# A decoder layer: stacked Q and K rows written by DMA in place of 0/1 products

## The chip, the cores and the metric

The kernel runs on one core of one Trainium2 chip. The metric is the device time of one execution in microseconds (us). A profiled execution has a time of its own, and a span: from its first to its last instruction.

## The reference, cut to what matters

A decoder layer in float32 over x of shape (4, 256, 256): layer norm and 16-head causal attention with head size 16, then a quantised product with a context, then a mixture of 32 experts of which 8 are taken. The change lies in the attention:

```python
Xn = layernorm(X) * ln_g + ln_b
Q = split_heads(Xn @ Wq + bq); K = split_heads(Xn @ Wk + bk); V = split_heads(Xn @ Wv + bv)
scores = einsum('bhqd,bhkd->bhqk', Q, K) / sqrt(16)      # causal mask, softmax over k
x = x + softmax(scores) @ V @ Wo + bo
```

## The kernel before

Each engine has its own instruction stream, written out by hand as a loop over `step`; semaphores tie the streams together. TensorE works in a rounded float32, so every exact value is carried as a high part (`h`) and a low part (`l`), and a product is the sum of hh, hl and lh.

**Units.** Q and K are projected in eight units of 128 rows (eight heads) by 512 columns (two batches). Units 0, 2, 4, 6 are Q and 1, 3, 5, 7 are K; units 0 to 3 hold batches 0 and 1, units 4 to 7 batches 2 and 3; 0, 1, 4, 5 serve the first four head pairs of their batches and the others the last four. For a unit, TensorE makes the product (`project`, in line 455), ScalarE rounds it into `ph` (line 740, in its `projected`), and VectorE writes what is left into `pl` (line 1204). Both tiles hold two units.

**Stacking.** A score product needs for each head 48 rows: for Q high, high, low, for K high, low, high, so that one product over 48 rows gives all three terms. Two heads stand in one tile, at partitions 0 and 64. `stack` makes this order by products with 0/1 matrices `R` (lines 904 and 905), four pairs of products per unit into PSUM, and `stack_evac` copies each result to `qst` or `kst` (lines 397 and 395 on ScalarE, for units 0 and 1 shared with VectorE). K's copy adds 1 to rows 48 and 49 of each head; Q's rows 48 and 49 are later overwritten with the negated row maximum, split in two, by four small DMAs per batch (line 582, waited for as `d_max`).

**Order of the steps.** Units 0 and 1 are done ahead of the loop. `UNITS` gives for units 2 to 7 the step of the projection and the two steps of the stacking. Steps 0 to 31 each make the scores of one head pair (`scores`, line 954, 64 rows at a time), whose row maxima VectorE reduces (lines 1350 and 1352). Eleven steps later (`LAG`) `scores_t` (line 975) makes the same scores transposed, now with the maximum subtracted by rows 48 and 49; ScalarE takes the exponential (line 791) and rounds it (line 797), GpSimd makes the rest (line 678), and three steps after that `attend` multiplies with the values. The projection of V (`values`), the layer norm of the rows and the quantising of the context (lines 660, 666 and 671 on GpSimd) lie between these. From step 48 the experts follow, and their products (line 455 again) fill the second half.

**SyncE's queue** issues, in this order: the first loads, the context `cw`, the four maximum DMAs of batch 0, the first two groups of expert weights (into `wstage`, which lies over `ph`), the maximum DMAs of batches 1 to 3, and all that the experts load later. It is in order: a DMA behind a waiting one waits too.

Of the kernel before, what the change touches and what calls it, by code (L numbers as in the profile page):

```python
# [52 lines left out]
AV_LAG = 3  # L53


UNITS = {2: (0, 1, 1), 3: (1, 2, 3), 4: (4, 5, 6), 5: (6, 7, 8), 6: (8, 9, 9), 7: (10, 11, 11)}
PROJECT, STACK0, STACK1 = range(3)
VALUES_AT = (0, 1, 2, 3, 5, 7, 9, 11)
LATE_ROWS = {1: 2, 2: 3}
CTX_MAX = {0: 0, 1: 1, 2: 2, 3: 3}  # L60
# [50 lines left out]
def decoder_layer(nc, consts, x, ctx_2048, ln_g, ln_b, Wq, bq, Wk, bk, Wv, bv, Wo, bo,  # L111
# [104 lines left out]
    with ExitStack() as ctx:  # L216
# [10 lines left out]
        d_const, d_par, d_bias, d_ctx, d_rw = (sem(n) for n in ("d_const", "d_par", "d_bias", "d_ctx", "d_rw"))  # L227
        d_x = [sem(f"d_x{b}") for b in range(NB)]
        d_w = [sem(f"d_w{i}") for i in range(4)]
        d_max = [sem(f"d_max{b}") for b in range(NB)]  # L230
        d_wst = [sem(f"d_wst{i}") for i in range(2)]
        d_wb = [sem(f"d_wb{i}") for i in range(2)]
# [15 lines left out]
        def bs(b):  # L248
            return slice(b * S, (b + 1) * S)

        def unit_of(step, phase):

            return next((u for u, steps in UNITS.items() if steps[phase] == step), None)

        def values_of(step):

# [29 lines left out]
        def load_routing(sp, r):  # L286

            n, buf, h = r % GROUPS, r % 2, r // GROUPS
            for c in range(CH):
                lo = c * P  # L290
                while lo < (c + 1) * P:
# [4 lines left out]
                                 .partition_broadcast(hi - lo)).then_inc(d_wb[buf], 16)  # L296
                    lo = hi

        WB_DMAS = 6
        WST_DMAS = 5  # L300

# [70 lines left out]

            return 2 + u % 2

        def stack_bank(u, lp):
            return (0, 1, 4, 5)[lp] if u < 2 else 4 + lp % 2

        def stacked_by_act(u, lp):

            return 2 * u + lp // 2 + 1 if u < 2 else 4 * (u - 1) + lp + 1  # L380

        def stack_evac(eng, u, which_eng, lps):


            half, which, mt = u // 4, u % 2, u % 4 // 2
            dst = kst if which else qst
            for lp in lps:
                k = 4 * u + lp
                eng.wait_ge(g["rp"], k + 1)
                o = dst[:, 4 * mt + lp, half * HALF:(half + 1) * HALF]  # L390
                i = ps[:, stack_bank(u, lp), :]
                one = cst[:, C_ONE * P:C_ONE * P + 1]
                if which_eng == 0:
                    if which:
                        ins = eng.activation(o, i, ACT.Identity, bias=one)
                    else:
                        ins = eng.activation(o, i, ACT.Copy)
                    ins.then_inc(g["rev"], 1)
                else:
                    if which:  # L400
                        ins = eng.tensor_scalar(o, i, one, None, ALU.add)
                    else:
                        ins = eng.tensor_copy(o, i)
                    ins.then_inc(g["rev2"], 1)
# [153 lines left out]
        @block.sync  # L558
        def _(sp):
            def load_rows(b):  # L560
                sp.dma_start(xs[:, 2 * b:2 * b + 2, :], x[b].rearrange("(t p) d -> p t d", p=P)).then_inc(d_x[b], 16)

            def load_weight(i, w):
                sp.dma_start(wraw[:, i], w.rearrange("(t p) n -> p t n", p=P)).then_inc(d_w[i], 16)

            load_rows(0)
            load_rows(1)
            load_weight(0, Wq)
            load_weight(1, Wk)
            load_rows(2)  # L570
            load_rows(3)
            load_weight(2, Wv)
            load_weight(3, Wo)
            sp.wait_ge(g["wqk"], 2)
            sp.dma_start(cw[:, :, :], ctx_2048.rearrange("e (a p) k -> p (e a) k", p=P)).then_inc(d_ctx, 16)

            for b in range(NB):
                sp.wait_ge(g["mnl"], b + 1)
                for a in range(2):
                    for j in range(2):  # L580
                        r0 = ROWS * a + MAXROW + j
                        sp.dma_start(qst[r0:r0 + 1, :, bs(b)].bitcast(F32),
                                     mneg[a:NH:2, j, :].bitcast(F32)).then_inc(d_max[b], 16)
                if b == 0:
                    sp.wait_ge(g["wlo"], 2)
                    sp.wait_ge(g["rp"], 32)
                    sp.wait_ge(g["csb"], NB)
                    for par_g in range(2):
                        load_group(sp, par_g, par_g)

            sp.wait_ge(g["t_ready"], NB * NPAIR)

            def store_routing(h):
# [12 lines left out]
            for r in range(2, ROUNDS):  # L606
                sp.wait_ge(g["ghi"], 3 * (r - 1))
                sp.wait_ge(g["glo"], 3 * (r - 1))
                load_group(sp, r % GROUPS, r % 2)
                if r == GROUPS:  # L610
                    store_routing(1)
                sp.wait_ge(g["tmul"], CH * (r - 1))
                load_routing(sp, r)
                if r == ROUNDS - 2:
                    for b in range(NB // 2):
                        store_rows(b)
            for b in range(NB // 2, NB):
                store_rows(b)
            sp.wait_ge(d_out, 16 * NB)
# [97 lines left out]
        def _(act):  # L717
# [16 lines left out]
            def projected(u):  # L734

                which, mt = u % 2, u % 4 // 2
                act.wait_ge(g["pj"], u + 1)
                if u >= 2:
                    act.wait_ge(g["rp"], 4 * (u - 1))
                act.activation(ph[:, u % 2], ps[:, project_bank(u), :], ACT.Identity,  # L740
                               bias=par[:, 4 + 2 * which + mt:5 + 2 * which + mt]).then_inc(g["phh"], 1)

# [22 lines left out]
            for step in range(STEPS):  # L765
                if step % 8 == 0 and 1 <= step // 8 <= NB:
                    b = step // 8 - 1
                    act.wait_ge(g["mtp"], b + 1)
                    if b:
                        act.wait_ge(d_max[b - 1], 64)  # L770
                    act.activation(mneg[:, 0, :], ps[0:NH, M1, 0:S], ACT.Copy, scale=-1.0
                                   ).then_inc(g["mng"], 1)
                u = unit_of(step, PROJECT)
                if u is not None:
                    projected(u)
                for i in range(2):
                    u = unit_of(step, STACK0 + i)
                    if u is not None:
                        stack_evac(act, u, 0, (2 * i, 2 * i + 1))
                if step in LATE_ROWS:  # L780
                    rows_hi(LATE_ROWS[step])
                for i in (2, 1, 0):
# [4 lines left out]
                if 0 <= m < NB * NPAIR:  # L787
# [3 lines left out]
                    act.activation(pt[:, m % 2], TB[:, :, P:512], ACT.Exp, scale=DH ** -0.5).then_inc(g["e_ready"], 1)  # L791
                    act.wait_ge(g["e_ready"], m + 1)
                    if m == 2:
                        act.wait_ge(g["rp"], 32)
                    if m >= 3:
                        act.wait_ge(g["av_ready"], m - 2)
                    act.activation(pth[m % 3][:, :], pt[:, m % 2], ACT.Copy).then_inc(g["ph16"], 1)  # L797
# [48 lines left out]
        def _(pe):  # L846
# [45 lines left out]
            def stack(u, lps):  # L892
# [6 lines left out]
                for lp in lps:  # L899
                    if u == 1:  # L900
                        pe.wait_ge(g["rev" if lp % 2 == 0 else "rev2"], lp // 2 + 1)
                    elif u >= 2 and (u > 2 or lp >= 2):
                        pe.wait_ge(g["rev"], stacked_by_act(u, lp) - 2)
                    pe.matmul(ps[:, stack_bank(u, lp), :], R[:, lp, 2 * which], ph[:, u % 2], start=True, stop=False)  # L904
                    pe.matmul(ps[:, stack_bank(u, lp), :], R[:, lp, 2 * which + 1], pl[:, u % 2], start=False,  # L905
                              stop=True).then_inc(g["rp"], 1)

            def values(t):
# [31 lines left out]
            def scores(n):  # L940

                b, hp = n // NPAIR, n % NPAIR
                if n == 0:
                    pe.wait_ge(g["rev2"], 4)
                if n in (0, 4, 16, 20):
                    last = {0: 1, 4: 3, 16: 5, 20: 7}[n]
                    pe.wait_ge(g["rev"], stacked_by_act(last, 3))
                if n:
                    pe.wait_ge(g["s_max"], 2 * n)
                for a in range(2):  # L950
                    rs = slice(ROWS * a, ROWS * (a + 1))
                    for qt in range(2):
                        c0 = b * S + qt * P
                        pe.matmul(SB[:, a, qt * S:(qt + 1) * S], qst[rs, hp, c0:c0 + P], kst[rs, hp, bs(b)],  # L954
# [7 lines left out]
            def scores_t(m):  # L962
# [3 lines left out]
                    pe.wait_ge(d_max[b], 64)  # L966
                if m == 0:
                    pe.wait_ge(g["pll"], 8)
                if m:
                    pe.wait_ge(g["e_ready"], m)  # L970
                for a in range(2):
                    rs = slice(ROWS * a, ROWS * (a + 1))
                    for half in range(2):
                        c0 = b * S + (1 - half) * P
                        pe.matmul(TB[:, a, half * S:(half + 1) * S], kst[rs, hp, c0:c0 + P], qst[rs, hp, bs(b)],  # L975
# [7 lines left out]
            def attend(m):  # L983
# [6 lines left out]
                if m == 0:  # L990
                    pe.wait_ge(g["rev"], stacked_by_act(7, 3))
# [27 lines left out]
            for step in range(STEPS):  # L1019
# [11 lines left out]
                u = unit_of(step, PROJECT)  # L1031
                if u is not None:
                    project(u)
                for i in range(2):
                    u = unit_of(step, STACK0 + i)
                    if u is not None:
                        stack(u, (2 * i, 2 * i + 1))
# [113 lines left out]
        def _(dve):  # L1151
# [193 lines left out]
            for step in range(STEPS):  # L1345
# [17 lines left out]
                u = unit_of(step, PROJECT)  # L1363
                if u is not None:
                    projected(u)
                if step == 0:
# [59 lines left out]
```

## Time and profile before

| | us |
|---|---|
| median of 3 runs (398.36 to 400.81) | 399.28 |
| time of the profiled execution | 398.41 |
| its span | 396.6 |
| busy: PE, POOL, DVE, ACT | 340.1, 280.5, 219.5, 209.9 |

PE is TensorE, POOL is GpSimd, DVE is VectorE, ACT is ScalarE, SP is SyncE; an engine's name with a q is its instruction queue. Busy times are sums over the whole span. What holds the end back is read from the chain of waits and from the timelines of single stretches.

### The profile page before, as it was taken

The page shows a single profiled execution, that of the slowest core. Times are in us where ns is not written, and L with a number is a line of the kernel's source. Part 1 is how long each engine was busy: PE and PEld are TensorE (multiplying, and loading weights), DVE is VectorE, ACT ScalarE, POOL GpSimd, SP SyncE. Part 2 cuts the span into 40 slices and gives each one's busy share as a digit, 9 for nine tenths or more (in the row PEclk, how much of TensorE's full clock was granted, in tenths as well). Part 3 has the DMA queues.
Part 4 walks back from the last instruction along what each step waited for, and adds up shares of the span by engine and source line. Part 5 has one row for each costly group of instructions (what it writes and reads, how often), then busy time and mean ns, then how long its engine had stood idle before and what let it go on. Part 6 is the DMA issues. An engine that isn't in the chain of part 4 may idle for free.

```text
span 396.6 us, 5796 instructions
## 1 busy us (share of the span) xinstructions
PE 340.1 (86%) x2037; PEld 266.0 (67%) x2037; DVE 219.5 (55%) x441; ACT 209.9 (53%) x340; POOL 280.5 (71%) x225
## 2 busy tenths in 40 slices
PE   2499798799989485394999898989999999999995
PEld 1377566466657274373887686868888888888883
DVE  4778566355785556715645754734445544445433
ACT  1347576688777776405545434644545545354331
POOL 4453749978789795972695977749968877887730
PEclk9999999789988777577899999999999999999999
DMA  6500000180000000004664456427753666546101
GB/s 224 170 0 2 1 2 3 37 206 2 5 2 4 2 2 0 0 2 144 171 170 129 132 139 198 129 72 205 196 161 106 165 169 198 148 145 189 52 0 53
DMA packets 53052, 37.05 MB, mean 93 GB/s; under 512 B 36024, under 2 KB 46688, under 8 KB 53024
## 3 DMA queue, kind: packets, MB, share of 16 engines
q1 hardware_dynamic: 52528, 35.93, 32.0%
q10 hardware_dynamic: 496, 0.76, 0.6%
q8 instruction: 16, 0.26, 0.3%
q14 instruction: 12, 0.10, 0.1%
HBM read 35.36 MB, written 1.18 MB: 92 GB/s over the span
## 4 chain that ended last, share of the span: by engine, by line
PE 67%; POOL 11%; DVE 8%; ACT 8%; issue 3%; DMA 2%; SPq 0%; POOLq 0%; DVEq 0%; ACTq 0%
PE ps L455 52%; POOL ptl L678 3%; PE ps L954 2%; DMA wraw<-in_L_attn_Wk 2%; ACT pt L791 2%; PE ps L975 2%; PE ps L1126 2%; DVE hl L554 2%; PE ps L904 2%; PE ps L958 1%; PE ps L978 1%; POOL vr L319 1%; PE ps L905 1%; POOL gl L352 1%; DVE zf L1183 1%
## 5 line engine op out<-in xcount | busy, mean ns | idle before, releaser
L352 POOL TENSOR_TENSOR gl<-wstage,gh 128x768 fp32r<-128x768 f32 x48 | 88.7, 1852 | 20.4 <-ACT gh L439 20.4
L365 POOL TENSOR_TENSOR tg<-sg,wb 128x512 f32<-128x512 f32 x48 | 70.2, 1462 | 27.1 <-ACT sg L425 25.3
L455 PE MATMUL ps<-zth,gh 128*128 128x512 f32 x192 | 77.5, 403 | 0.7 <-ACT sg L425 0.7
L554 DVE TENSOR_TENSOR hl<-hf,hh 128x512 fp32r<-128x512 f32 x48 | 53.1, 1105 | 42.4 <-ACT hh L429 42.4
L455 PE MATMUL ps<-ztl,gh 128*128 128x512 f32 x192 | 76.1, 397 | 0.0
L455 PE MATMUL ps<-zth,gl 128*128 128x512 f32 x192 | 76.0, 396 | 0.0
L429 ACT ACTIVATE hh<-hf 128x512 fp32r<-128x512 f32 x48 | 30.2, 630 | 70.9 <-DVE hf L550 70.9
L550 DVE TENSOR_TENSOR hf<-ps,tg 128x512 f32<-128x512 f32 x48 | 33.2, 691 | 57.2 <-POOL tg L365 55.8
L678 POOL TENSOR_TENSOR ptl<-pt,pth 128x768 f16<-128x768 f32 x32 | 52.8, 1652 | 10.1 <-ACT pth L797 9.8
L439 ACT ACTIVATE gh<-wstage 128x768 fp32r<-128x768 f32 x48 | 39.9, 839 | 20.8 <-PE ps L455 12.5
L455 PEld LDWEIGHTS ps<-zth,gh 128*128 128x128 f32 x192 | 37.0, 193 | 8.8 <-ACT sg L425 1.1
L455 PEld LDWEIGHTS ps<-zth,gl 128*128 128x128 f32 x192 | 36.9, 192 | 8.0
L455 PEld LDWEIGHTS ps<-ztl,gh 128*128 128x128 f32 x192 | 37.1, 193 | 7.4
L455 PE MATMUL ps<-hh,gh 128*128 128x512 f32 x96 | 37.9, 394 | 3.9 <-DVE hl L554 3.9
L455 PE MATMUL ps<-hh,gl 128*128 128x512 f32 x96 | 37.4, 390 | 0.0
L455 PE MATMUL ps<-hl,gh 128*128 128x512 f32 x96 | 37.4, 389 | 0.0
L791 ACT ACTIVATE pt<-ps 128x768 f32<-128x768 f32 x32 | 25.8, 807 | 14.3 <-PE ps L978 11.3
L425 ACT ACTIVATE sg<-ps 128x512 f32<-128x512 f32 x48 | 28.2, 587 | 0.9 <-PE ps L455 0.6
L797 ACT ACTIVATE pth<-pt 128x768 f16<-128x768 f32 x32 | 27.0, 844 | 1.0
L329 POOL TENSOR_TENSOR rstd<-rs_in,cst 128x2 f32<-128x2 f32 x12 | 8.5, 706 | 24.6 <-DVE nmr L1168 15.2
L455 PEld LDWEIGHTS ps<-hh,gh 128*128 128x128 f32 x96 | 18.0, 188 | 9.6 <-issue 4.2
L1350 DVE TENSOR_REDUCE mx<-ps 128x2 f32<-128x256 f32 x32 | 13.3, 417 | 18.9 <-PE ps L958 18.7
(153 smaller groups left out, 631.3 us busy)
## 6 DMA issues: line engine op xcount, KB each, us to landing
wstage<-in_L_ffn_w_gate SPq DMA_DIRECT2D x32, 192.0 KB, 3.7
wstage<-in_L_ffn_w_up SPq DMA_DIRECT2D x32, 192.0 KB, 4.3
wstage<-in_L_ffn_w_down SPq DMA_DIRECT2D x16, 384.0 KB, 5.0
wb<-routing_t SPq DMA_DIRECT2D x32, 192.0 KB, 3.0
wb<-routing_t SPq DMA_DIRECT2D x32, 128.0 KB, 2.9
wb<-routing_t SPq DMA_DIRECT2D x32, 64.0 KB, 2.8
xs<-in_x SPq DMA_DIRECT2D x4, 256.0 KB, 6.4
cw<-in_ctx SPq DMA_DIRECT2D x1, 1024.0 KB, 5.6
```

The source lines that it names most:

```text
L352: pool.tensor_tensor(gl[:, r % 2, part], wstage[:, r % 2, part], gh[:, r % 2, part].bitcast(F32), ALU.subtract).then_inc(g["glo"], 1)
L365: pool.tensor_tensor(tg[:, q % 2], sg[:, q % 2], wb[:, r % 2, c], ALU.mult).then_inc(g["tmul"], 1)
L425: act.activation(sg[:, q % 2], ps[:, q % 2, :], ACT.Silu).then_inc(g["silu"], 1)
L429: act.activation(hh[:, q % 3], hf[:, q % 2], ACT.Copy).then_inc(g["hhi"], 1)
L439: act.activation(gh[:, r % 2, part], wstage[:, r % 2, part], ACT.Copy).then_inc(g["ghi"], 1)
L455: mm = pe.matmul(dst, a, b, start=first and k == 0 and j == 0, stop=last and k == n - 1 and j == 2, skip_group_check=True)
L550: dve.tensor_tensor(hf[:, q % 2], ps[:, 2 + q % 2, :], tg[:, q % 2], ALU.mult).then_inc(g["hmul"], 1)
L554: dve.tensor_tensor(hl[:, q % 3], hf[:, q % 2], hh[:, q % 3].bitcast(F32), ALU.subtract).then_inc(g["hlo"], 1)
L678: pool.tensor_tensor(ptl[m % 3][:, :], pt[:, m % 2], pth[m % 3][:, :], ALU.subtract).then_inc(g["pl16"], 1)
L791: act.activation(pt[:, m % 2], TB[:, :, P:512], ACT.Exp, scale=DH ** -0.5).then_inc(g["e_ready"], 1)
L797: act.activation(pth[m % 3][:, :], pt[:, m % 2], ACT.Copy).then_inc(g["ph16"], 1)
L1350: dve.tensor_reduce(mx[:, b, 0, 2 * hp:2 * hp + 2], SB[:, :, 0:P], AX.X, ALU.max).then_inc(g["s_max"], 1)
```

## The change

Units 0 and 1 stay as they are. For units 2 to 7 `stack` and its evacuations are gone. In their place SyncE issues 24 DMAs per unit, each of which copies the 16 rows of one head's high or low part, 512 columns of 4 bytes, from `ph` or `pl` to its place in `qst` or `kst`. Six more DMAs carry the rows of ones of K to where no unit with ScalarE's added 1 writes them. Units 4 to 7 are projected at steps 4, 5, 6 and 7 instead of 4, 6, 8 and 10. The copies stand in SyncE's queue ahead of the maximum DMAs of batch 0. Since rows 50 to 63 are no longer written, `scores` reads 48 rows and `scores_t` 50.

The core of the diff:

```diff
-UNITS = {2: (0, 1, 1), 3: (1, 2, 3), 4: (4, 5, 6), 5: (6, 7, 8), 6: (8, 9, 9), 7: (10, 11, 11)}
-PROJECT, STACK0, STACK1 = range(3)
+PROJECT_AT = {2: 0, 3: 1, 4: 4, 5: 5, 6: 6, 7: 7}
...
+        def stack_rows(sp, u):
+
+            half, which, mt = u // 4, u % 2, u % 4 // 2
+            dst = kst if which else qst
+            copies = (ph, pl, ph) if which else (ph, ph, pl)
+            sp.wait_ge(g["phh"], u + 1)
+            sp.wait_ge(g["pll"], u + 1)
+            for a in range(2):
+                for i, src in enumerate(copies):
+                    r0 = ROWS * a + i * DH
+                    for lp in range(HB):
+                        s0 = 2 * DH * lp + DH * a
+                        sp.dma_start(dst[r0:r0 + DH, HB * mt + lp, half * HALF:(half + 1) * HALF].bitcast(F32),
+                                     src[s0:s0 + DH, u % 2].bitcast(F32)).then_inc(d_stack[u], 16)
...
+            for u in (2, 3):
+                stack_rows(sp, u)
+            sp.wait_ge(g["rev"], 4)
+            sp.wait_ge(g["rev2"], 4)
+            for a in range(2):
+                r = slice(ROWS * a + MAXROW, ROWS * a + MAXROW + 2)
+                for lo, half in ((HB, 0), (0, 1), (HB, 1)):
+                    sp.dma_start(kst[r, lo:lo + HB, half * HALF:(half + 1) * HALF].bitcast(F32),
+                                 kst[r, 0:HB, 0:HALF].bitcast(F32)).then_inc(d_one, 16)
+            for u in range(4, 8):
+                stack_rows(sp, u)
 
             for b in range(NB):
                 sp.wait_ge(g["mnl"], b + 1)
...
-                    sp.wait_ge(g["rp"], 32)
+                    for u in range(2, 8):
+                        sp.wait_ge(d_stack[u], 16 * STACK_DMAS)
...
-                if u >= 2:
+                if u in (2, 3):
                     act.wait_ge(g["rp"], 4 * (u - 1))
+                if u >= 4:
+                    act.wait_ge(d_stack[u - 2], 16 * STACK_DMAS)
...
-                if n in (0, 4, 16, 20):
-                    last = {0: 1, 4: 3, 16: 5, 20: 7}[n]
-                    pe.wait_ge(g["rev"], stacked_by_act(last, 3))
+                if n in (4, 16, 20):
+                    u = {4: 2, 16: 4, 20: 6}[n]
+                    pe.wait_ge(d_stack[u], 16 * STACK_DMAS)
+                    pe.wait_ge(d_stack[u + 1], 16 * STACK_DMAS)
...
-                    rs = slice(ROWS * a, ROWS * (a + 1))
+                    rs = slice(ROWS * a, ROWS * a + MAXROW)
```

On SyncE's queue, from the context's load on, there stood before the maximum DMAs of batch 0 (`qst<-mneg`) and then the experts' weights; the brackets name the semaphores that a row waits for:

```order
7 L575 DMA cw<-in_ctx 128x8x256 [waits s_wqk]
8 L582 DMA qst<-mneg 1x8x256 [waits s_mnl]
9 L582 DMA qst<-mneg 1x8x256 x3
10 L279 DMA wstage<-in_L_ffn_w_gate 128x4x96 [waits s_csb,s_rp,s_wlo]
11 L279 DMA wstage<-in_L_ffn_w_gate 128x4x96
12 L279 DMA wstage<-in_L_ffn_w_up 128x4x96 x2
```

Now, on the same queue, the last of the six units' copies (unit 7) and what follows it; units 2 to 6 stand ahead of it in the same manner:

```order
37 L312 DMA kst<-ph 16x512 [waits s_pll,s_phh]
38 L312 DMA kst<-ph 16x512 x3
39 L312 DMA kst<-pl 16x512 x4
40 L312 DMA kst<-ph 16x512 x8
41 L312 DMA kst<-pl 16x512 x4
42 L312 DMA kst<-ph 16x512 x4
43 L606 DMA qst<-mneg 1x8x256 [waits s_mnl]
44 L606 DMA qst<-mneg 1x8x256 x3
45 L280 DMA wstage<-in_L_ffn_w_gate 128x4x96 [waits d_stack5,d_stack6,d_stack4,d_stack7,d_stack3,s_csb,d_stack2,s_wlo]
```

So 150 DMAs have come between the context's load and the maximum DMAs of batch 0.

On ScalarE, from the rounding of unit 4 (step 4) to the first maximum (`mneg`, step 8), there stood before the roundings `ph`, the evacuations of `qst` and `kst`, and parts of the values (`vs`):

```order
35 L740 ACTIVATE ph<-ps,par 128x512 [waits s_rp,s_pj]
36 L313 ACTIVATE vs<-vr 128x16x16 [waits s_vsub] x2
37 L397 ACTIVATE qst<-ps 128x512 [waits s_rp] x2
38 L313 ACTIVATE vs<-vr 128x16x16 [waits s_vsub]
39 L313 ACTIVATE vs<-vf 128x16x16 [waits s_vev]
40 L740 ACTIVATE ph<-ps,par 128x512 [waits s_rp,s_pj]
41 L397 ACTIVATE qst<-ps 128x512 [waits s_rp] x2
42 L313 ACTIVATE vs<-vr 128x16x16 [waits s_vsub]
43 L395 ACTIVATE kst<-ps,cst 128x512 [waits s_rp] x2
44 L313 ACTIVATE vs<-vr 128x16x16 [waits s_vsub]
45 L313 ACTIVATE vs<-vf 128x16x16 [waits s_vev]
46 L771 ACTIVATE mneg<-ps 16x256 [waits s_mtp]
```

Now, in the same stretch:

```order
32 L767 ACTIVATE ph<-ps,par 128x512 [waits d_stack2,s_pj]
33 L330 ACTIVATE vs<-vr 128x16x16 [waits s_vsub] x2
34 L767 ACTIVATE ph<-ps,par 128x512 [waits d_stack3,s_pj]
35 L330 ACTIVATE vs<-vr 128x16x16 [waits s_vsub]
36 L330 ACTIVATE vs<-vf 128x16x16 [waits s_vev]
37 L767 ACTIVATE ph<-ps,par 128x512 [waits d_stack4,s_pj]
38 L330 ACTIVATE vs<-vr 128x16x16 [waits s_vsub]
39 L767 ACTIVATE ph<-ps,par 128x512 [waits d_stack5,s_pj]
40 L330 ACTIVATE vs<-vr 128x16x16 [waits s_vsub]
41 L330 ACTIVATE vs<-vf 128x16x16 [waits s_vev]
42 L798 ACTIVATE mneg<-ps 16x256 [waits s_mtp]
```

The evacuations are gone, all four roundings stand ahead of the first maximum, and each waits for the copies of the unit two before it.

## Rows read from the trace of the kernel before

**Rows 1.** The page's part 4: the chain that ended last, by engine, by line.

```profile
PE 67%; POOL 11%; DVE 8%; ACT 8%; issue 3%; DMA 2%; SPq 0%; POOLq 0%; DVEq 0%; ACTq 0%
PE ps L455 52%; POOL ptl L678 3%; PE ps L954 2%; DMA wraw<-in_L_attn_Wk 2%; ACT pt L791 2%; PE ps L975 2%; PE ps L1126 2%; DVE hl L554 2%; PE ps L904 2%; PE ps L958 1%; PE ps L978 1%; POOL vr L319 1%; PE ps L905 1%; POOL gl L352 1%; DVE zf L1183 1%
```

**Rows 2.** The chain in order of time, 44 to 76 us: start, us, what.

```profile
44.83 0.76 DVE pl L1204
45.63 0.50 PE ps L904
...
58.67 0.61 ACT qst L397
59.41 0.47 PE ps L904
...
71.90 1.23 POOL cq L671
73.13 1.60 POOL ptl L678
74.73 0.64 POOL vr L319
75.72 0.80 ACT pt L791
```

**Rows 3.** Groups by line between 25 and 68.4 us.

```profile
L904 PE MATMUL ps<-ph,R 128*128 128x512 f32 x24 | 10.3, 429 | 2.2 <-DVE pl L1204 1.1 <-ACT qst L397 0.7 <-ACT kst L395 0.4
L905 PE MATMUL ps<-pl,R 128*128 128x512 f32 x24 | 9.4, 393 | 0.0
L395 ACT ACTIVATE kst<-ps,cst 128x512 fp32r<-128x512 f32 x12 | 7.6, 681 | 1.9 <-PE ps L905 1.9
L397 ACT ACTIVATE qst<-ps 128x512 fp32r<-128x512 f32 x12 | 6.5, 594 | 0.9 <-PE ps L905 0.8
L1204 DVE SCALAR_TENSOR_TENSOR pl<-ps,par,ph 128x512 fp32r<-128x512 f32 x6 | 4.5, 750 | 3.2 <-ACT ph L740 3.2
L740 ACT ACTIVATE ph<-ps,par 128x512 fp32r<-128x512 f32 x6 | 4.1, 685 | 6.8 <-PE ps L455 6.8
```

**Rows 4.** TensorE's timeline: start, us, line, operation, idle time before it.

```profile
40.98 0.51 PE L954 MATMUL ps<-kst,qst 64*128 64x256 f32 x4 [1.63 <-ACT kst L395]
41.67 0.50 PE L455 MATMUL ps<-zth,wh 128*128 128x512 f32 x1
...
42.93 0.40 PE L455 MATMUL ps<-zth,wl 128*128 128x512 f32 x1
...
52.43 0.28 PE L455 MATMUL ps<-wh,zth 128*128 128x256 f32 x1
52.55 0.28 PE L455 MATMUL ps<-wl,zth 128*128 128x256 f32 x1
...
68.44 0.51 PE L975 MATMUL ps<-qst,kst 64*128 64x256 f32 x4
```

**Rows 5.** VectorE's timeline: the low part of unit 2.

```profile
28.34 0.75 DVE L1204 SCALAR_TENSOR_TENSOR pl<-ps,par,ph 128x512 fp32r<-128x512 f32 x1 [0.32 <-ACT ph L740]
```

**Rows 6.** SyncE's timeline: start, us from the first issue's start to the last's end.

```profile
56.37 2.85 SPq L582 DMA_DIRECT2D qst<-mneg  x4
...
179.40 0.35 SPq L596 DMA_DIRECT2D routing_t<-wT_sb  x1
181.09 6.25 SPq L294 DMA_DIRECT2D wb<-routing_t  x12
```

**Rows 7.** ScalarE's queue: two of the small loads at the start.

```profile
1.75 0.26 ACTq L720 DMA_DIRECT2D prow<-in_L_attn_ln_b  x1
2.04 0.27 ACTq L720 DMA_DIRECT2D prow<-in_L_attn_bq  x1
```

**Rows 8.** Line 294's 96 DMAs: from the issue's start to landing.

```profile
DMA to landing us min/median/max: 2.4/2.8/4.4
```

**Rows 9.** Busy time in stretches, with granted clock, DMA share and rate.

```profile
68.40:76.00 7.60, 5.63 (x49) 3.06 (x48) 3.49 (x7) 4.93 (x10) 7.60 (x8) 0.93 0.00 0
76.00:86.00 10.00, 9.23 (x90) 6.23 (x90) 3.96 (x9) 7.47 (x11) 7.89 (x6) 0.71 0.85 213
```

More of the change, by code:

```diff
@@ L229, in decoder_layer @@
         d_w = [sem(f"d_w{i}") for i in range(4)]
+        d_stack = [sem(f"d_stack{u}") for u in range(8)]
+        d_one = sem("d_one")
         d_max = [sem(f"d_max{b}") for b in range(NB)]
@@ L249, in bs, with unit_of @@
             return slice(b * S, (b + 1) * S)
-        def unit_of(step, phase):
-            return next((u for u, steps in UNITS.items() if steps[phase] == step), None)
+        def unit_of(step):
+            return next((u for u, at in PROJECT_AT.items() if at == step), None)
         def values_of(step):
@@ L297, in load_routing @@
                     lo = hi
+        def stack_rows(sp, u):
[11 more added lines that the diff above has]
+                                     src[s0:s0 + DH, u % 2].bitcast(F32)).then_inc(d_stack[u], 16)
+        STACK_DMAS = 2 * 3 * HB
         WB_DMAS = 6
@@ L373, in project_bank, with stack_bank @@
             return 2 + u % 2
[L375 to L380, printed above, removed]
+        def stack_bank(lp):
+            return (0, 1, 4, 5)[lp]
         def stack_evac(eng, u, which_eng, lps):
@@ L390, in stack_evac @@
                 o = dst[:, 4 * mt + lp, half * HALF:(half + 1) * HALF]
-                i = ps[:, stack_bank(u, lp), :]
+                i = ps[:, stack_bank(lp), :]
                 one = cst[:, C_ONE * P:C_ONE * P + 1]
@@ L772, in _ @@
                                    ).then_inc(g["mng"], 1)
-                u = unit_of(step, PROJECT)
+                u = unit_of(step)
                 if u is not None:
                     projected(u)
[L776 to L779, printed above, removed]
                 if step in LATE_ROWS:
@@ L793, in _ @@
                     if m == 2:
-                        act.wait_ge(g["rp"], 32)
+                        act.wait_ge(g["rp"], 8)
                     if m >= 3:
@@ L901, in stack @@
                         pe.wait_ge(g["rev" if lp % 2 == 0 else "rev2"], lp // 2 + 1)
[L902 to L905, printed above, removed]
+                    pe.matmul(ps[:, stack_bank(lp), :], R[:, lp, 2 * which], ph[:, u % 2], start=True, stop=False)
+                    pe.matmul(ps[:, stack_bank(lp), :], R[:, lp, 2 * which + 1], pl[:, u % 2], start=False,
                               stop=True).then_inc(g["rp"], 1)
@@ L943, in scores @@
                 if n == 0:
+                    pe.wait_ge(g["rev"], 4)
                     pe.wait_ge(g["rev2"], 4)
-                if n in (0, 4, 16, 20):
-                    last = {0: 1, 4: 3, 16: 5, 20: 7}[n]
-                    pe.wait_ge(g["rev"], stacked_by_act(last, 3))
+                if n in (4, 16, 20):
+                    u = {4: 2, 16: 4, 20: 6}[n]
+                    pe.wait_ge(d_stack[u], 16 * STACK_DMAS)
+                    pe.wait_ge(d_stack[u + 1], 16 * STACK_DMAS)
                 if n:
@@ L968, in scores_t @@
                     pe.wait_ge(g["pll"], 8)
+                    pe.wait_ge(d_one, 16 * 6)
                 if m:
@@ L971, in scores_t @@
                 for a in range(2):
-                    rs = slice(ROWS * a, ROWS * (a + 1))
+                    rs = slice(ROWS * a, ROWS * a + MAXROW + 2)
                     for half in range(2):
@@ L1030, in _ @@
                     scores(step)
-                u = unit_of(step, PROJECT)
+                u = unit_of(step)
                 if u is not None:
                     project(u)
[L1034 to L1037, printed above, removed]
                 if step in LATE_ROWS:
@@ L1362, in _ @@
                     collect_heads(m // HB)
-                u = unit_of(step, PROJECT)
+                u = unit_of(step)
                 if u is not None:
```

2 lines of the change are left out of this document (removed).

## The prediction

> **What bounds the kernel now.** I read the page's chain of waits first. More than half of the span is the experts' products in line 455 [rows 1]; the change does not touch them, and they end later by as much as attention ends later. The removed stacking is 3% of the span on that chain (2% for L904, 1% for L905) [rows 1]. Then I read the chain in order of time, up to the softmax. Stacking is on it: it goes from the low part of a unit to L904, and later from an evacuation `qst` to L904 [rows 2]. From 71.9 us on it runs through GpSimd, whose context work (`cq`) holds the first softmax remainder `ptl` until 73.13 us, and the third exponential starts only at 75.72 us [rows 2]. The first transposed scores stand at 68.44 us [rows 4]. This point, step 11, is my marker: it needs the row maxima of batch 0 in `qst`, and everything after it in attention follows in a fixed order. What the change is worth is by how much it moves this marker, less what the stretch behind it can give back.
>
> **What it removes.** In this stretch 24 pairs of 0/1 products, 10.3 + 9.4 us of TensorE, and 12 + 12 evacuations, 7.6 + 6.5 us of ScalarE [rows 3]. Not all of it is path: the waits that L904 itself caused sum to 2.2 us [rows 3], and TensorE stood idle 1.63 us for one evacuation at step 4 [rows 4]. If nothing came in its place, the marker could move forward by the products of units 4 to 7, which stand between step 4 and the marker: 16 pairs at 19.7/24 = 0.82 us are 13.1 us of records, and since these overlap I take half, 6.6 us. The score products with 48 and 50 rows instead of 64 I cost at nothing: four products of 64 rows and 256 columns take 0.51 us [rows 4], and products of 128 rows with the same 256 columns start 0.12 us apart [rows 4], so the columns set the pace and not the rows. Bounds from these two: 0.13 against 0.12 us on some 256 products, 2.6 us either way if rows mattered.
>
> **What it adds: SyncE's queue.** Six units with 24 DMAs, and six for the ones. They are issued one by one, ahead of the maximum DMAs that the marker needs. The price of one issue, `d`, decides. No row shows a copy of 16 rows from SBUF to SBUF. The nearest: 0.35 us for `routing_t`, 32 rows of the same 2 KB out of SBUF, standing alone; 6.25/12 = 0.52 us apart for `wb`, 32 to 96 such rows, in a run; 2.85/4 = 0.71 us apart for `qst<-mneg`, the only copy within SBUF, but of another shape (eight partitions into one) [rows 6]; and 0.26 us for a load of two short rows on ScalarE's queue [rows 7]. I take 0.45 us, between the one that stands alone and the run, since these copies have the rows of `routing_t` and are issued in a run. For the bounds I keep 0.29 us (2.04 - 1.75, from one start to the next of those loads [rows 7]) and 0.71 us.
>
> The Trainium skill speaks against this reckoning in one place: by DMA: Bandwidth & Descriptors, "Issuing engines are not separate DMA queues", the time on the sequencer that starts a DMA is usually small relative to the DMA itself. By that rule the copies would cost what their bytes cost, and the marker would not be late; it is the third rival below. The rows just named do not agree with it for transfers of this size: the issue alone takes 0.26 to 0.71 us.
>
> **The sum for the marker, step by step.**
> 1. Unit 2's low part ends at 28.34 + 0.75 = 29.1 us [rows 5]; nothing ahead of it changes. From there SyncE issues units 2 and 3 without a break: 48 d = 21.6 us, until 50.7.
> 2. Step 4's scores now wait for both units on TensorE; before they started at 40.98 us [rows 4]. The shortest landing in the trace is 2.4 us from the issue's start [rows 8], so 1.95 us after its end: 52.7 us. Behind this wait on TensorE stand unit 4's projection and all later steps, and through them ScalarE, VectorE and SyncE.
> 3. Unit 4: from the start of the scores to the end of the projection 42.93 + 0.40 - 40.98 = 2.35 us [rows 4], then 0.69 us for `ph` and 0.75 us for `pl` [rows 3], 3.9 us with the gaps. So SyncE can go on at 56.6 us. The six DMAs for the ones fit in the 5.9 us that it waits here (1.7 us at 0.29 each, 4.3 at 0.71); without this cover they would be added.
> 4. Units 4 to 7: 96 d = 43.2 us, until 99.8. ScalarE rounds units 6 and 7 only when the copies of units 4 and 5 have landed, which is one unit (10.8 us) ahead of need, so SyncE stays busy. VectorE waits behind each rounding, and so do the maxima of steps 7 and 8; they are in by some 86 us (unit 5's copies land at 80.2, then its rounding and two steps), long before SyncE comes to them.
> 5. The four maximum DMAs of batch 0 stand behind all this: 2.85 us [rows 6], until 102.7, and 2.4 - 0.71 = 1.7 us to landing: 104.4 us.
>
> In general the marker comes at 39.6 + 144 d. It was at 68.44 us, so it is **36 us late**.
>
> **What is given back.** GpSimd's context work, which held the third exponential, is done during the wait, except one `cq` in step 12. From marker to third exponential were 75.72 - 68.44 = 7.3 us. Without a queue on GpSimd the rounding and the first `ptl` set it: transposed scores 0.9, exponential and rounding 1.6, `ptl` 1.6, gap 0.2, together 4.3 us, at the higher clock. But TensorE will have stood mostly idle, and the granted clock after the idle at 73 to 76 us fell from 0.93 to 0.71 on average, between its levels of 2.4 and 1.2 GHz [rows 9]; I take 2 us of the 3. After that, attention and the experts have the order that they had. The first expert weights come behind the marker DMAs too, but are used only in step 43, so I cost that at nothing; if the cover were gone it would be their transfer, some 10 us [rows 9]. The copies' bytes, 144 times 32 KB or 4.7 MB, are 22 us at the 213 GB/s that this trace shows [rows 9], spread over 65 us of issue: hidden.
>
> Sum: 398.4 + 36 - 2 = **432 us**, made against the profiled execution, which lies 0.9 us under the median of 399.28; I leave the number as it is.
>
> **The rivals.**
> - *The price of `qst<-mneg`.* It is the only row of a copy within SBUF. With d = 0.71 the marker comes at 141.8 us, 73.4 us late: 398.4 + 73.4 - 2 = 470 us. Against it: its shape, eight partitions into one, is unlike any of these copies.
> - *Cheap issues.* With d = 0.29, the price of the small loads, the marker comes at 81.4 us: 398.4 + 13 - 2 = 409 us. Against it: every other row of SyncE is dearer.
> - *Not slower: the issue is not what a run of DMAs costs.* If only the bytes count, 22 us over 144 copies are d = 0.154 and the marker is free of SyncE at 61.8 us; then the engines set it, at best 6.6 us earlier than before, so the kernel ends at 392 us. It decides at d = 0.21: there 39.6 + 144 d is 70.4, and with the 2 us given back the time is that of before. For it speaks that the stacking was on the chain; against it, that no issue in the trace is below 0.26 us.
> - *The copies as such are slow.* Each reads 16 partitions and writes 16. Where four partitions' worth of lanes serve each copy, transfers in a row would set the pace rather than issues. No row shows such a copy alone, so I can bound it only by `wb`'s pace, 0.52 us: 442 us, inside my range.
>
> On the last point the Trainium skill gives a figure: by SBUF — State Buffer, "Door 1: The DMA port swizzle", 16 neighbouring partitions reach 4 of 16 ports, measured there at 104 GB/s. An estimate from that page is 0.32 us for each copy of 32 KB; with it as the pace the marker would come at 85.7 us and the kernel end at 414 us. No row here shows it.
>
> **How the numbers follow.** My forecast, d between 0.39 and 0.52 (the marker at 95.8 to 114.5 us, the time at 424 to 442 us), gets 0.50; the price of `qst<-mneg` or near it, d up to 0.71, gets 0.27; issues at 0.29 to 0.39 us (409 to 424 us) get 0.16; not slower 0.05, of which 0.03 for faster by over 1%; dearer than 0.71 gets 0.02. Differences within 1% could hardly be told from none in this kernel. The range from 412 to 470 leaves out the not slower case, the cheapest issues and the dearest. All cases but one lie above 403 us, so slower has 0.95.
>
> **What would show it.** In the changed profile: SyncE's queue busy with copies almost without a break from 29 to about 100 us, except some 6 us after unit 3; 24 issues of a unit in 10.8 us; TensorE idle before the scores of step 4 until 52.7 us, released by a DMA; ScalarE waiting in front of the roundings of units 6 and 7 for DMAs; the first transposed scores at 104 us, released by the maximum DMAs; and from there to the end the same length as before within some 2 us. It is wrong if the issues run closer than 0.39 or wider than 0.52 us apart, if transfers queue up so that landings come several us after the issue, if the clock stays low for longer than it did, or if the marker is late and the end is not.

## The result and the profile after

| | before | after |
|---|---|---|
| median of 4 runs each, us | 400.0 | 473.53 (472.78 to 473.83) |
| time of the profiled execution, us | 398.41 | 473.28 |
| its span, us | 396.6 | 471.5 |
| first transposed scores (the marker), us | 68.44 | 132.43 |
| from there to the span's end, us | 328.2 | 339.1 |

The kernel takes 1.184 times as long (95% interval 1.180 to 1.189). The prediction was 432 us with a range to 470. The sign held, and so did the mechanism of the larger part: the marker waits for SyncE's queue. The size did not. The marker is 64.0 us late where 36 were forecast, and the stretch behind it is 10.9 us longer where 2 us were to come back. The two sum to the 74.9 us by which the spans differ.

Part 4 of the page after, the chain that ended last by engine and by line; it answers to [rows 1]:

```profile
PE 57%; SPq 19%; POOL 8%; DVE 5%; ACT 5%; issue 3%; DMA 2%; POOLq 0%; DVEq 0%; ACTq 0%
PE ps L468 43%; SPq L312 18%; POOL ptl L703 4%; PE ps L977 2%; PE ps L999 2%; PE ps L981 2%; PE ps L1002 2%; DMA wraw<-in_L_attn_Wk 2%; PE ps L1144 1%; PE ps L1021 1%; DVE hl L567 1%; POOL gl L369 1%; DVE xs L1308 1%; POOL zs L356 1%; POOL rstd L346 1%
```

SyncE's queue had 0% of the chain before and has 19% now, of which 18 points are line 312, the copies (SPq is its queue). The experts' products are line 468 now.

SyncE's queue after: start, us from the first issue's start to the last's end, number of issues behind the x. It answers to [rows 6].

```profile
29.50 5.79 SPq L312 DMA_DIRECT2D qst<-ph  x8
35.33 2.50 SPq L312 DMA_DIRECT2D qst<-pl  x4
...
60.68 4.09 SPq L596 DMA_DIRECT2D kst<-kst  x6
67.26 4.99 SPq L312 DMA_DIRECT2D qst<-ph  x8
...
128.38 2.73 SPq L606 DMA_DIRECT2D qst<-mneg  x4
```

But for the first eight, eight copies take some 5.0 us (4.99 here) and four 2.5. One issue is 0.59 us (the next fence) and the next starts some 0.04 us later, so a copy costs 0.63 us. From 67.26 us to the maximum DMAs at 128.38 are 61.1 us for 96 copies, 0.637 each, with nothing between them.

The 96 copies from `ph`, and the landing of all copies of line 312 (ns of one issue as least/median/most, start of the first and the last in us; landing in us, from the issue's start):

```profile
L312 SPq DMA_DIRECT2D qst<-ph x48: 535/589/1197, 29.5 to 110.1; - x48
L312 SPq DMA_DIRECT2D kst<-ph x48: 528/589/591, 45.5 to 127.7; - x48
...
DMA to landing us min/median/max: 1.9/2.0/2.9
```

TensorE's timeline after: the scores of step 4 and the marker, with the idle time ahead of each in brackets. They answer to [rows 4].

```profile
62.02 0.80 PE L977 MATMUL ps<-kst,qst 48*128 48x256 f32 x4 [24.77 <-DMA kst<-ph]
...
132.43 0.80 PE L999 MATMUL ps<-qst,kst 50*128 50x256 f32 x4 [19.49 <-DMA qst<-mneg]
```

Both waits end with a DMA, as predicted, but 9.3 and 28 us later than the sum had them.

Stretches behind the marker, after: stretch, its length, busy time (count) of PE, PEld (TensorE's loading of weights), DVE, ACT and POOL, granted clock, DMA share, GB/s.

```profile
132.40:148.00 15.60, 15.57 (x103) 9.51 (x104) 5.38 (x11) 9.17 (x13) 9.58 (x7) 0.50 0.55 138
148.00:164.00 16.00, 16.00 (x132) 11.41 (x130) 5.66 (x13) 10.08 (x14) 7.70 (x7) 0.50 0.06 17
164.00:178.00 14.00, 14.00 (x121) 9.96 (x119) 7.75 (x17) 8.23 (x12) 8.09 (x7) 0.63 0.01 2
178.00:190.00 12.00, 9.61 (x122) 6.49 (x122) 9.11 (x27) 9.12 (x14) 9.56 (x9) 1.00 0.02 3
```

For more than 31 us behind the marker TensorE never pauses and yet is granted 0.50, its lower level, 1.2 GHz. The same part of the work ran before at 0.93, 0.71 [rows 9] and then 1.00 (the first fence of the next section). TensorE sets the pace here: in the first three stretches it is busy 45.57 of 45.6 us, and VectorE, ScalarE and GpSimd at most 63% of any of them.

### The profile page after: what moved, and what is told of

Same layout as the page of the kernel before. It is cut to its first block, busy times and chain, and to the rows that moved or that the text cites. A ratio compares the mean times of both kernels' runs of the same rounds, so it can differ in the third digit from the quotient of the medians.

```text
span 471.5 us, 5824 instructions
## 1 busy us (share of the span) xinstructions
PE 344.6 (73%) x1989; PEld 268.8 (57%) x1989; DVE 222.7 (47%) x441; ACT 197.4 (42%) x316; POOL 280.3 (59%) x225
## 4 chain that ended last, share of the span: by engine, by line
PE 57%; SPq 19%; POOL 8%; DVE 5%; ACT 5%; issue 3%; DMA 2%; POOLq 0%; DVEq 0%; ACTq 0%
PE ps L468 43%; SPq L312 18%; POOL ptl L703 4%; PE ps L977 2%; PE ps L999 2%; PE ps L981 2%; PE ps L1002 2%; DMA wraw<-in_L_attn_Wk 2%; PE ps L1144 1%; PE ps L1021 1%; DVE hl L567 1%; POOL gl L369 1%; DVE xs L1308 1%; POOL zs L356 1%; POOL rstd L346 1%
## 5 line engine op out<-in xcount | busy, mean ns | idle before, releaser
L977 PE MATMUL ps<-kst,qst 48*128 48x256 f32 x128 | 21.5, 423 | 31.5 <-DMA kst<-ph 24.8
L814 ACT ACTIVATE pt<-ps 128x768 f32<-128x768 f32 x32 | 25.9, 809 | 43.5 <-PE ps L1002 40.4
L999 PE MATMUL ps<-qst,kst 50*128 50x256 f32 x128 | 20.9, 413 | 23.2 <-DMA qst<-mneg 19.5
L977 PEld LDWEIGHTS ps<-kst,qst 48*128 48x128 f32 x128 | 13.4, 254 | 40.9 <-issue 29.4
L336 POOL TENSOR_TENSOR vr<-vf,vs 128x256 f32<-128x256 f32 x8 | 5.6, 694 | 45.5 <-ACT vs L330 45.5
```

## The experiments

The theory after the result had two parts. **Issue:** a copy within SBUF occupies the queue that starts it for 0.63 us, and 144 of them make the marker late. **Rows:** reading 48 and 50 rows leaves the clock at its lower level for longer and costs the rest. Rivals: the transfers pace the copies, not the issues; the bytes of the copies matter, wherever they stand; the shape of `qst<-mneg` made it dear, so its agreement with the copies is chance; the tail's loss comes from the late marker and not from the rows. The tail is the stretch from the marker to the span's end. Each ratio is against the kernel before, timed anew beside the run: 399.05 us, and 399.46 us for the last three runs.

### Only the rows

```diff
 # the kernel before; scores, and then scores_t
-                    rs = slice(ROWS * a, ROWS * (a + 1))
+                    rs = slice(ROWS * a, ROWS * a + MAXROW)
...
-                    rs = slice(ROWS * a, ROWS * (a + 1))
+                    rs = slice(ROWS * a, ROWS * a + MAXROW + 2)
```

> The kernel before, with its products for stacking, in which only the score products are cut: 48 rows in scores and 50 in the transposed scores instead of 64. Theory (rows): the score products with fewer rows keep TensorE's granted clock low for longer, and this is what made the stretch behind the marker 11 us longer in the changed kernel instead of 2 us shorter. Then this kernel reaches its first transposed scores at 68.4 us as before, the clock falls at about 75 us as before and does not come back at 82 us but some tens of us later, and the time is 408 to 414 us. Rival (idle): the clock stayed low in the changed kernel because TensorE had stood idle for so long. Then the rows are free here and the time is that of before, 400 us within 2.

409.33 us (407.83 to 413.3), ratio 1.028 (1.021 to 1.034). Its marker is at 68.2 us, 0.2 us before that of the kernel before, so all of the loss lies behind it. Stretches of the kernel before, columns as above:

```profile
76.00:86.00 10.00, 9.23 (x90) 6.23 (x90) 3.96 (x9) 7.47 (x11) 7.89 (x6) 0.71 0.85 213
86.00:97.00 11.00, 10.54 (x134) 7.11 (x134) 6.85 (x15) 9.50 (x14) 9.04 (x8) 1.00 0.09 27
97.00:108.00 11.00, 10.66 (x133) 7.97 (x132) 7.70 (x18) 8.44 (x12) 8.74 (x9) 1.00 0.02 4
```

The same stretches with 48 and 50 rows:

```profile
76.00:86.00 10.00, 9.74 (x74) 6.60 (x75) 2.46 (x6) 6.39 (x10) 6.81 (x6) 0.50 0.85 223
86.00:97.00 11.00, 11.00 (x95) 8.06 (x94) 4.82 (x11) 6.79 (x10) 6.17 (x6) 0.50 0.06 18
97.00:108.00 11.00, 11.00 (x83) 7.49 (x84) 4.70 (x10) 5.59 (x7) 6.74 (x6) 0.50 0.00 0
```

Its first four transposed products on TensorE's timeline:

```profile
68.19 0.51 PE L975 MATMUL ps<-qst,kst 50*128 50x256 f32 x4
```

Ahead of 76 us the two are alike (0.93 [rows 9] and 0.89 granted from 68.4 us on), and behind it both fall. With 64 rows the clock is back by 86 us; with 48 and 50 TensorE goes on at 0.50 through 108 us, busy without a pause, and gets through 178 products from 86 to 108 us instead of 267. A product itself is not slower: four of 50 rows take 0.51 us at the higher clock, as four of 64 did [rows 4]. The rows are worth about 10 us here, and only by way of the clock.

### The change, with 64 rows

Rows 48 to 63 of units 2 to 7 are zeroed by 12 DMAs at the start; the ones, which belong into rows 48 and 49 of K, go behind them and ahead of the copies.

```diff
 # the kernel after
+            for dst in (qst, kst):
+                for a in range(2):
+                    r = slice(ROWS * a + MAXROW, ROWS * (a + 1))
+                    for lo, half in ((HB, 0), (0, 1), (HB, 1)):
+                        sp.dma_start(dst[r, lo:lo + HB, half * HALF:(half + 1) * HALF].bitcast(F32),
+                                     zeros_bf[r, :].bitcast(F32).unsqueeze(1).to_broadcast([DH, HB, HALF])
+                                     ).then_inc(d_zero, 16)
...
-                    rs = slice(ROWS * a, ROWS * a + MAXROW)
+                    rs = slice(ROWS * a, ROWS * (a + 1))
```

> The changed kernel with 64 rows in all score products again; rows 48 to 63 of units 2 to 7 are zeroed by 12 DMAs early on SyncE's queue, in time in which it had nothing to do, and the six DMAs for the ones come before the copies. The copies and their number are the same, so the marker stays at 132 us within 2. Theory (rows): the clock comes back within some 10 us after the marker, and the time falls from 473.5 to 460 to 465 us. Rival (idle): the clock stays low as long as it did and the time stays at 473.5 within 2.

468.07 us (467.75 to 468.61), ratio 1.173 (1.170 to 1.177): less than after, but above the 460 to 465 us expected. SyncE's queue:

```profile
12.74 5.75 SPq L595 DMA_DIRECT2D qst<-zeros_bf  x6
18.54 6.34 SPq L595 DMA_DIRECT2D kst<-zeros_bf  x6
31.47 4.04 SPq L604 DMA_DIRECT2D kst<-kst  x6
35.62 5.01 SPq L313 DMA_DIRECT2D qst<-ph  x8
```

TensorE at the marker:

```profile
137.96 0.80 PE L1011 MATMUL ps<-qst,kst 64*128 64x256 f32 x4 [19.48 <-DMA qst<-mneg]
```

The stretches behind it, columns as above:

```profile
137.90:152.00 14.10, 14.04 (x89) 8.32 (x90) 4.09 (x8) 8.66 (x12) 8.38 (x6) 0.51 0.43 113
152.00:168.00 16.00, 15.33 (x203) 10.56 (x201) 10.63 (x23) 13.73 (x20) 12.70 (x11) 1.00 0.22 53
```

The zeros landed so late that the ones, which wait for them, start at 31.47 us and the copies at 35.62 us, 6.1 us later than after. So the marker is 5.5 us later, and that is what the expectation missed. From the marker to the end are 466.8 - 138.0 = 328.8 us, 10.3 less than after and 0.6 more than before. The clock is back at 1.00 some 14 us behind the marker; in after it stood at 0.50 for 31.6 us and at 0.63 for the 14 us that followed. Marker late and tail long are thus two separate losses: here the marker is as late as ever and the tail has its old length. That refutes the rival that the late marker made the tail long.

### The price of an issue, by itself

Groups of four DMAs at the end of the kernel before, each group waiting for the one ahead of it; the added work is in its time (428.12 us, one run).

```diff
+            for c in cs:
+                sp.dma_start(dst[0:16, c], src[16:32, c]).then_inc(d_probe, 16)
+            sp.wait_ge(d_probe, 64)
+            for c in cs:
+                sp.dma_start(probe_dram[0:16, c], src[16:32, c]).then_inc(d_probe, 16)
...
```

> The kernel before, and behind its last output eight groups of four DMAs on SyncE's queue, with a wait for landing after each group: 16 rows of 2 KB from SBUF to SBUF (the shape of the copies), the same to DRAM, the same from DRAM, 32 rows and 128 rows of 2 KB within SBUF, 16 rows of 512 bytes, 8 rows of 1 KB and 2 rows of 512 bytes within SBUF. Its time is longer by what is added, some 35 us, and says nothing. Theory (issue): a copy within SBUF is dear to issue whatever its size, so 16 rows of 2 KB and of 512 bytes take the same 0.59 us each, 2 rows hardly less, and the same shape to or from DRAM takes 0.35 to 0.45 us. Rival (transfer): the queue waits for the transfer of 16 partitions; then the quarter of the bytes takes clearly less, 0.35 us or under, and 128 rows take more.

SyncE's queue: 16 rows of 2 KB within SBUF, the same to DRAM, from DRAM, 32 rows within SBUF, 128 rows, 16 rows of 512 B, 8 of 1 KB, 2 of 512 B:

```profile
396.73 2.48 SPq L626 DMA_DIRECT2D zs<-xs  x4
400.62 1.73 SPq L629 DMA_DIRECT2D probe_t<-xs  x4
403.61 1.69 SPq L632 DMA_DIRECT2D zs<-probe_t  x4
406.75 2.42 SPq L635 DMA_DIRECT2D zs<-xs  x4
410.62 2.47 SPq L638 DMA_DIRECT2D zs<-xs  x4
415.04 2.45 SPq L641 DMA_DIRECT2D zs<-xs  x4
418.69 2.69 SPq L644 DMA_DIRECT2D zs<-xs  x4
422.55 2.40 SPq L647 DMA_DIRECT2D zs<-xs  x4
```

Within SBUF four issues take 2.40 to 2.69 us, from 2 rows of 512 B to 128 rows of 2 KB, 256 times the bytes. With DRAM at one end they take 1.69 and 1.73. So within SBUF neither size nor number of rows sets the price, and for the same 16 rows of 2 KB it hangs on whether both ends lie in SBUF. Other shapes to or from DRAM were not tried; `wb`, from DRAM, had gone out 0.52 us apart [rows 6]. So `qst<-mneg` [rows 6] was the right kin of the copies, and `routing_t` and `wb`, which go to and from DRAM, were not.

### Two queues

ScalarE issues the copies of every second head, right behind its rounding of the unit, and SyncE the others.

```diff
 # the kernel after
-        def stack_rows(sp, u):
+        def stack_rows(sp, u, heads_of=(0,)):
...
-            for a in range(2):
+            for a in heads_of:
...
+                    stack_rows(act, u, (1,))
```

> The changed kernel with each unit's 24 copies issued from two queues: the 12 of each pair's first head by SyncE as now, the 12 of the second head by ScalarE right after its rounding of the unit. Theory (issue): each queue pays 0.63 us per copy for itself, so a unit takes 7.6 us plus some 1.5 us for the next rounding, which now stands behind the copies on ScalarE; the scores of step 4 start at about 48 us instead of 62 and the marker comes at 93 to 98 us instead of 132; with a stretch behind it as long as now the time is 436 us (432 to 442). Rival (transfer): the pace is that of the DMA engines or of the 16 partitions, so both queues together bring no more copies per us, and the time stays within 5 us of 473.5.

449.48 us (448.49 to 451.12), ratio 1.126 (1.122 to 1.130). SyncE's queue:

```profile
92.35 2.50 SPq L312 DMA_DIRECT2D kst<-pl  x4
...
99.24 2.73 SPq L606 DMA_DIRECT2D qst<-mneg  x4
```

ScalarE's queue beside it, and the value part (`vs`) behind the copies:

```profile
92.64 2.54 ACTq L312 DMA_DIRECT2D kst<-pl  x4
...
97.78 0.43 ACT L330 ACTIVATE vs<-vr 128x256 bf16<-128x256 f32 x1 [8.74 <-issue]
```

GpSimd's next step (`vr`), and VectorE's context work (`cm`):

```profile
98.60 0.66 POOL L336 TENSOR_TENSOR vr<-vf,vs 128x256 f32<-128x256 f32 x1 [8.38 <-ACT vs L330]
100.29 0.87 DVE L528 TENSOR_SCALAR cm<-cw 128x512 uint32<-128x512 uint32 x1 [1.08 <-POOL cw L685]
```

TensorE's next scores, and the marker:

```profile
103.33 0.80 PE L978 MATMUL ps<-kst,qst 48*128 48x256 f32 x4 [7.51 <-DVE mx L1371]
...
108.33 0.80 PE L1000 MATMUL ps<-qst,kst 50*128 50x256 f32 x4
```

Each queue keeps its own pace, SyncE 0.63 and ScalarE 0.64 us, side by side, and a copy still lands 2.0 us after its issue starts. So two copies go in the time of one, and the transfers do not set the pace: that rival is out. The marker comes 24.1 us earlier than after, but 10 us later than the latest expected (98 us), and the time is 7 us above the highest (442 us). No DMA is the reason. The maximum DMAs start at 99.24 us and would be in by some 102. TensorE waits instead for VectorE's maxima, these stand behind `cm`, `cm` waits for GpSimd, and GpSimd for the value part `vs`, which ScalarE could start only when its 12 issues were out, at 97.78 us. The issue time had moved onto an engine with work of its own.

### Two units behind the maximum DMAs

The copies of units 6 and 7 stand behind the maximum DMAs of batch 0, the first weights behind those of batch 1.

```diff
 # the kernel after, SyncE
-            for u in range(4, 8):
+            for u in (4, 5):
                 stack_rows(sp, u)
...
+                    for u in (6, 7):
+                        stack_rows(sp, u)
+                if b == 1:
```

> The changed kernel with the copies of units 6 and 7 moved on SyncE's queue from before the maximum DMAs of batch 0 to behind them, and the first expert weights from behind those of batch 0 to behind those of batch 1. All copies are still made, 48 and 50 rows as in the changed kernel. Theory (queue): the marker waits for what stands ahead of the maximum DMAs and for nothing else. Copies of unit 5 land at 100 us, the rounding of unit 7, two steps and the maximum DMAs follow, so the marker comes at 108 to 113 us instead of 132. The copies of units 6 and 7 then last until 139 us and are needed at step 20, nine steps of 3.1 us behind the marker, also at 137 to 141 us, so they are mostly hidden; the maximum DMAs of batch 1 behind them take back some 5 us. Time 453 to 461 us. Rival (volume): attention waits for the copies as a whole wherever they stand, step 20 then waits as long as step 11 did, and the time stays within 5 us of 473.5.

459.04 us (457.74 to 461.16), ratio 1.152 (1.147 to 1.156). The number of copies is the same and the ratio 0.033 lower than that of the change, some 13 us; so what they cost hangs on where they stand in the queue, and not on their number or bytes alone. SyncE's queue:

```profile
104.68 2.73 SPq L606 DMA_DIRECT2D qst<-mneg  x4
...
137.01 2.48 SPq L312 DMA_DIRECT2D kst<-ph  x4
139.54 2.72 SPq L606 DMA_DIRECT2D qst<-mneg  x4
```

TensorE at the first scores that need the maxima of batch 1:

```profile
143.58 0.80 PE L1002 MATMUL ps<-qst,kst 50*128 50x256 f32 x4 [3.47 <-DMA qst<-mneg]
```

The marker is at 113.0 us, 19.4 us earlier; from there to the end it is 346.4 us, 7.3 longer than after. Part of that is read off: the second half of the copies now holds up the maxima of batch 1, and TensorE stands 3.47 us for them. What made up the rest was not separated.

### Weights later, alone

The control for the next kernel: in the kernel before, the first weights are loaded behind the maximum DMAs of batch 1.

```diff
-                if b == 0:
+                if b == 1:
```

> The kernel before with one change as a control: the first expert weights are loaded behind the maximum DMAs of batch 1 instead of batch 0. They are used only from step 43 on, so both theories expect the time of before, within 2 us.

399.32 us in 12 runs (397.11 to 401.47), ratio 1.001 (0.9985 to 1.0035): no difference.

### Copies only where the queue has time

64 rows; units 2, 3, 6 and 7 stacked by products, only units 4 and 5 by copies, from tiles of their own, with the maximum DMAs of batch 0 between the two units; units 5, 6, 7 projected at steps 5, 6, 8; weights as in the control.

```diff
 # the kernel before
+COPIED = (4, 5)
...
+            stack_rows(sp, 4)
...
+                    stack_rows(sp, 5)
+                if b == 1:
```

> The kernel before with 64 rows, in which only units 4 and 5 are copied by DMA, since their rows are needed at step 16 and no earlier: unit 4's copies ahead of the maximum DMAs of batch 0 (from 46 to 61 us, and these DMAs are ready at 56 and needed by 66), unit 5's behind them (64 to 79 us, step 16 is at 80), each from roundings of their own place so that no rounding waits for a copy; rows 48 to 63 zeroed early, first expert weights behind the maximum DMAs of batch 1, units 5, 6 and 7 projected at steps 5, 6 and 8. Theory (hidden): 0.63 us per copy costs nothing where SyncE has nothing else to do and nobody waits; TensorE loses 16 products (3.7 us at their pace) and ScalarE 8 evacuations (5.1 us) in steps 5 to 8, the marker comes 2 to 5 us earlier, at 63 to 66 us, and the time is 393 to 398 us. Rival (cover): GpSimd's context work holds the first softmax remainder until 73 us anyway, so an earlier marker brings nothing and the time is that of the control with the weights loaded later, within 1.5 us. Second rival: the maximum DMAs behind unit 4's copies come late and the time is over 401 us.

398.85 us in 12 runs (397.61 to 399.49), ratio 0.9994 (0.9975 to 1.0013): no difference. SyncE's queue:

```profile
60.88 2.74 SPq L625 DMA_DIRECT2D qst<-mneg  x4
63.71 2.45 SPq L322 DMA_DIRECT2D kst<-phc  x4
```

TensorE at the marker:

```profile
64.93 0.80 PE L1030 MATMUL ps<-qst,kst 64*128 64x256 f32 x4 [0.58 <-DMA qst<-mneg]
```

GpSimd's context work ahead of the first softmax remainder:

```profile
70.07 1.28 POOL L718 TENSOR_TENSOR cq<-cw,cm 128x512 bf16<-128x512 f32 x1
71.30 1.65 POOL L725 TENSOR_TENSOR ptl<-pt,pth 128x768 f16<-128x768 f32 x1
```

Stretches, columns as above:

```profile
62.00:76.00 14.00, 11.64 (x66) 6.52 (x66) 7.56 (x12) 6.30 (x10) 14.00 (x13) 0.55 0.20 45
76.00:86.00 10.00, 9.19 (x83) 6.31 (x82) 3.60 (x8) 5.89 (x9) 5.95 (x5) 0.61 0.11 24
86.00:95.00 9.00, 8.84 (x113) 5.83 (x111) 5.56 (x13) 8.38 (x12) 7.25 (x7) 1.00 0.87 219
```

Eight pairs of products and their evacuations are gone, and the marker is 3.5 us earlier, at 64.93 us, where it was expected (63 to 66). The time was not: 393 to 398 us were expected, and the median lies 0.5 us under that of the control, far less than the runs of either kernel differ among themselves. So the rival, that an earlier marker brings nothing, held for the time. GpSimd, busy all through 62 to 76 us with the context, reaches the first `ptl` only 1.8 us earlier than before (73.13 us, [rows 2]), and TensorE is granted 0.55 and 0.61 here, where the kernel before had 0.96 from 62 to 76 us and 0.71 from 76 to 86 [rows 9]. Which of the two took how much of the 3.5 us was not separated.

## Why the prediction was wrong, point by point

**The price of an issue: the step that failed.** The sum took d = 0.45 us, "since these copies have the rows of `routing_t` and are issued in a run". It was 0.63. In the prediction's own formula 39.6 + 144 d this gives 130.3 us against 132.43 measured, so 25.9 of the 28 us that the marker missed come from d alone. The other 2.1 are small terms: unit 2's copies start 0.4 us later, their first eight take 0.8 us more than eight do later, units 4 to 7 go out 0.637 us apart (0.6 us), unit 4's copies start 5.2 us after step 4's scores instead of 3.9, since TensorE ran at its lower level by then (four score products 0.80 us instead of 0.51), and two landings came 0.5 and 0.4 us earlier than taken. (The 2.4 us that the sum read as the shortest landing in the trace was that of line 294 alone; one `routing_t` had landed in 1.7 us.) The kin was picked by row count and by standing in a run; the probes show that within SBUF the row count does not matter, that four in a group go at the pace of 96, and that the ends matter. The row of `qst<-mneg`, set aside for its shape, was the only copy within SBUF and was right to 0.08 us. With d = 0.63 and all else as it stood the sum gives 398.4 + 61.9 - 2 = 458 us, which lies in the range, in the case with a chance of 0.27. What carried the time beyond the range, another 15 us, is the tail (12.9 us) and the small terms (2.1).

**The rows "I cost at nothing": the second step that failed.** The reasoning held for a product: 64 and 50 rows take the same 0.51 us at the higher clock, 64 and 50 the same 0.80 at the lower. The bounds, 2.6 us either way, came from the duration of products and had no place for the clock, which two kernels show to hang on the rows here: 10 us with nothing else changed, and 10.3 us of the tail when the changed kernel reads 64 again.

**What is given back.** 2 us were forecast, none came. Even with 64 rows the tail is 0.6 us longer than before, with 0.51 granted in the first 14 us behind the marker. What GpSimd's finished context work gave against that was not measured by itself.

**What held.** SyncE's queue sets the marker, and the marker brings 64.0 of the 74.9 us. DMAs released step 4's scores and the marker. The ones were hidden behind unit 3 (4.09 us of issue, done 2.5 us before unit 4's first copy). SyncE went without a break through units 4 to 7, and ScalarE waited for DMAs ahead of the roundings of units 6 and 7 (28.2 us in two waits). The first weights, loaded later, cost nothing, as the control shows for the kernel before. The rival with the price of `qst<-mneg` gave 470 us, near the result, but by two misses that cancel: a marker 9.4 us too late and a tail 13 us too short.

**The issue against the whole copy.** Issues cost 0.63 us each, and the copies landed 2.0 us after their issue began, so the issue is about a third of a copy, and in a run it is all of it. The rival by which only the bytes count put the kernel's end at 392 us. The Trainium skill, DMA: Bandwidth & Descriptors, "Issuing engines are not separate DMA queues", calls the time to start a DMA usually small relative to the DMA itself; the trace does not agree for a run of copies of this size. With two queues a copy went out each 0.32 us and still landed in 2.0 us. The same section of the Trainium skill says that issuing on several engines saves only this time, and the two queues agree with that. The estimate from the Trainium skill, SBUF — State Buffer, "Door 1: The DMA port swizzle", 0.32 us for a copy, is not refuted: at this pace the transfers were no bound.

**Still open.** Why TensorE is granted the lower level for longer with 48 and 50 rows: the runs show that it depends on the rows and what it costs, not by what mechanism. In the last kernel the clock was low for longer with 64 rows too, so the rows are not the only thing.

## What to carry to other kernels

Price a DMA's issue by a row with the same kind of ends, not the same shape, and multiply it by all that stand ahead of the DMA that matters. Here copies in small pieces left the time as it was only in a queue that had idle time and little urgent behind them; put on an engine with work of its own, they delayed that work instead. An edit that leaves the duration of a product alone can still change the clock at which the following hundred run, so look at the granted clock of a stretch before calling such an edit free.

## What the runs showed of the hardware

- With both ends in SBUF an issue took 0.56 to 0.64 us on SyncE, from 1 KB to 256 KB alike, and 0.61 us on ScalarE (copies of 32 KB); on SyncE, with one end in DRAM and 32 KB, it took 0.42 us (medians).
- Two queues issue side by side without slowing each other: 0.63 and 0.64 us each.
- Products of 48 and 50 rows in place of 64 left TensorE at 1.2 GHz from 76 us through 108 us where it had been back at 2.4 GHz by 86.
